# Middle layers: hats of two norms moved from POOL to DVE, and one high part and one feed-forward pair from ACT to DVE

**Trace summary.** One profiled execution on the slowest core, in us unless ns is written; L12 is line 12 of the kernel. 1 busy time (PEld: TensorE's weight loads), 2 busy tenths in 40 slices (PEclk: granted clock), 3 DMA queues, 4 the chain that ended last, 5 costly groups with the idle time before them and its releaser, 6 DMA issues. The chain is left out here.

```text
span 3476.2 us, 81973 instructions
## 1 busy us (share of the span) xinstructions
PE 3076.5 (89%) x28275; PEld 2675.0 (77%) x28400; DVE 1980.9 (57%) x4082; ACT 1959.7 (56%) x7922; POOL 1653.2 (48%) x2002
## 2 busy tenths in 40 slices
PE   7999998699999998458999999998999999848887
PEld 5999997489999998346888888887888888746664
DVE  2455544344444444236777777778777777625665
ACT  2444443234444444236777777777777777626775
POOL 1233323114444454503666666666666666652444
PEclk8999999899999999669999999999999999978998
DMA  2222221311111110312222222233111111122321
GB/s 102 62 72 67 78 72 37 139 34 37 52 51 51 51 44 26 118 51 64 83 71 66 65 70 61 85 102 107 60 49 56 59 59 55 32 76 67 101 86 56
DMA packets 218094, 232.77 MB, mean 67 GB/s; under 512 B 41920, under 2 KB 183232, under 8 KB 215360
## 3 DMA queue, kind: packets, MB, share of 16 engines
q1 hardware_dynamic: 217920, 230.49, 21.0%
HBM read 148.57 MB, written 65.01 MB: 61 GB/s over the span
## 5 line engine op out<-in xcount | busy, mean ns | idle before, releaser
L1735 ACT ACTIVATE middle_stage<-middle_psum,middle_neg_max 128x128 f32<-128x128 f32 x2048 | 727.7, 387 | 358.0 <-DVE middle_neg_max L1715 357.6
L1735 ACT ACTIVATION_READ_ACCUMULATOR middle_stage<-middle_psum,middle_neg_max 128x1 f32 x2048 | 462.6, 226 | 0.0
L1715 DVE TENSOR_REDUCE middle_neg_max<-middle_psum 128x4 f32<-128x512 f32 x512 | 336.8, 679 | 61.8 <-PE middle_psum L1678 61.7
L1689 PE MATMUL middle_psum<-middle_eye,middle_stage 128*128 128x128 f32 x2048 | 320.9, 280 | 19.3 <-DVE middle_p_turned_odd L1721 9.4
L1689 PEld LDWEIGHTS middle_psum<-middle_eye,middle_stage 128*128 128x128 f32 x2048 | 231.8, 142 | 70.8 <-issue 46.2
L1637 POOL COPY middle_inverse_row<-middle_inverse 128x128 f32<-128x128 f32 x256 | 68.5, 297 | 380.0 <-DVE middle_inverse L1604 345.8
L1802 POOL TENSOR_SCALAR middle_n_z<-middle_n_z,middle_n_moments,middle_n_rstd 128x256 f32<-128x256 f32 x192 | 234.7, 1229 | 20.3 <-POOL middle_n_rstd L1797 20.3
L536 POOL TENSOR_TENSOR cross_ff_hidden_lo<-cross_ff_relu,cross_ff_hidden_hi 128x256 fp32r<-128x256 f32 x128 | 101.2, 792 | 278.6 <-DVE cross_ff_hidden_hi L531 278.6
L1917 POOL TENSOR_TENSOR middle_ff_hidden_lo<-middle_ff_relu,middle_ff_hidden_hi 128x256 fp32r<-128x256 f32 x256 | 184.1, 740 | 56.6 <-DVE middle_ff_hidden_hi L1911 56.6
L97 PE MATMUL middle_psum<-middle_n_yt_hi,middle_w_lo 128*128 128x256 f32 x640 | 195.1, 305 | 14.7 <-DVE middle_n_yt_lo L1849 10.0
L1721 DVE COPY middle_p_turned_odd<-middle_psum 128x512 f32<-128x512 f32 x256 | 174.5, 682 | 34.6 <-PE middle_psum L1689 34.5
(11 more groups left out here) (341 smaller groups left out, 10870.1 us busy)
## 6 DMA issues: line engine op xcount, KB each, us to landing
middle_stage<-middle_a_k SPq DMA_DIRECT2D x1024, 16.0 KB, 1.8
middle_xt_hi<-x_hi SPq DMA_DIRECT2D x32, 256.0 KB, 2.7
middle_xt_lo<-x_lo SPq DMA_DIRECT2D x32, 256.0 KB, 3.0
middle_ct_hi<-context_hi SPq DMA_DIRECT2D x32, 256.0 KB, 2.9
middle_ct_lo<-context_lo SPq DMA_DIRECT2D x32, 256.0 KB, 3.1
middle_x_rows<-x_rows SPq DMA_DIRECT2D x32, 256.0 KB, 2.7
middle_mask_flags<-flags SPq DMA_DIRECT2D x128, 64.0 KB, 1.9
x_rows<-middle_n_z SPq DMA_DIRECT2D x32, 256.0 KB, 2.2
```

The costliest lines, as they stand in the source:

```text
L1689: ins = pe.transpose(banks.psum[:, TURN_BANK, x * SEQ:(x + 1) * SEQ], self.sh.p_wide[:, 4 * b + t, x, :], self.sh.eye[:])
L1715: dve.tensor_reduce(self.sh.neg_max[:, 4 * b + t, :], psum[:, SCORE_BANKS[t], :].rearrange("p (x k) -> p x k", x=4), AX_X, ALU.max, negate ...
L1735: ins = act.activation(self.sh.p_wide[:, 4 * b + t, x, :], psum[:, SCORE_BANKS[t], x * SEQ:(x + 1) * SEQ], ACT.Exp, bias=self.sh.neg_max[: ...
```

**Starting point.**

| | before |
|---|---|
| time, median of 3 | 3469.91 us |
| profiled execution, its own time | 3477.88 us |
| its span | 3476.2 us |
| PE busy | 3076.5 us, 89% |
| DVE busy | 1980.9 us, 57% |
| ACT busy | 1959.7 us, 56% |
| POOL busy | 1653.2 us, 48% |
| granted clock of PE, mean | 0.957 |
| 1800 to 2200 us: one POOL hat, 128x256 | 1229 ns |
| 2000 to 2100 us: PE / DVE / ACT / POOL busy of 100 us | 94 / 72 / 74 / 64 |

**Reference program.**

```python
sa = _mha(x, x, x, tgt_mask, ...)              # 16 heads of 16
x = _ln(x + sa, ln1_g, ln1_b)                  # first norm
ca = _mha(x, enc_output, enc_output, memory_mask, ...)
x = _ln(x + ca, ln2_g, ln2_b)                  # second norm
ff = jax.nn.relu(x @ ff_w1 + ff_b1) @ ff_w2 + ff_b2
x = _ln(x + ff, ln3_g, ln3_b)                  # third norm

def _ln(x, g, b):
    m = jnp.mean(x, axis=-1, keepdims=True)
    v = jnp.var(x, axis=-1, keepdims=True)
    return (x - m) * jax.lax.rsqrt(v + LN_EPS) * g + b
```

**Modification.** In the second step (x1) and in the fourth (y1) POOL makes the variance and the reciprocal root of a norm and DVE the two hats, behind its first turned copy. There DVE also takes the second turned copy before the third maximum. In the fourth step DVE also makes the high part of the first norm's columns, which ACT made, and evicts the third feed-forward pair (m = 4) from PSUM with bias and ReLU, which ACT did. The third norm's hat stays on POOL.

```diff
+    def pool_rstd(self, pool, r):
+        pool.wait_ge(self.moments_ready.sem, self.moments_ready.at(r, B2))
+        pool.sem_inc(self.gate.sem, 1)
+        pool.tensor_scalar(self.variance[:], self.moments[:, :, 1], EPS, None, ALU.add) \
+            .then_inc(self.var_made.sem, 1)
+        pool.wait_ge(self.var_made.sem, self.var_made.at(r, 1))
+        pool.tensor_tensor(self.rstd[:], self.variance[:], self.sh.minus_half[:, 0:B2], ALU.pow) \
+            .then_inc(self.rstd_made.sem, 1)
+
+    def dve_hat(self, dve, r):
+        dve.wait_ge(self.rstd_made.sem, self.rstd_made.at(r, 1))
+        dve.sem_inc(self.gate.sem, 1)
+        for b in range(B2):
+            dve.tensor_scalar(self.z[:, b, :], self.z[:, b, :], self.moments[:, b, 0:1],
+                              self.rstd[:, b:b + 1], ALU.subtract, ALU.mult) \
+               .then_inc(self.hat_ready.sem, 1)
...
+    def dve_hi(self, dve, r):
+        dve.wait_ge(self.turned_ready.sem, self.turned_ready.at(r, 1))
+        dve.tensor_copy(self.yt.hi[:], self.y[:]).then_inc(self.hi_ready.sem, 1)
...
+    def dve_relu(self, dve, r, psum, m):
+        dve.wait_ge(self.hidden_in_psum.sem, self.hidden_in_psum.at(r, m // 2 + 1))
+        for i in range(2):
+            dve.tensor_scalar(self.relu[:, (m + i) % FF_SLOTS16, :], psum[:, EV_BANK, i * T2:(i + 1) * T2],
+                              self.b1[self.stream.of(r)][:, m + i:m + i + 1], 0.0, ALU.add, ALU.max) \
+               .then_inc(self.hidden_ready.sem, 1)
@@ ACT, fourth step
                     norm1.act(act, r, psum)
-                    norm1.act_hi(act, r)
                 exp(y1_next, 2)
-                if ok(-2):
-                    ff.act_relu(act, Back(r, 2), psum, 4)
                 exp(y1_next, 3)
@@ DVE, second step
                 maximum(x1[2], 0)
                 turned(x1[1], 0)
+                if ok(-2):
+                    norm2.dve_hat(dve, Back(r, 2))
                 maximum(x1[2], 1)
+                turned(x1[1], 1)
                 maximum(x1[2], 2)
-                turned(x1[1], 1)
                 maximum(x1[2], 3)
@@ DVE, fourth step
                 maximum(y1[2], 0)
                 turned(y1[1], 0)
+                if ok(0):
+                    norm1.dve_hat(dve, r)
                 maximum(y1[2], 1)
+                turned(y1[1], 1)
                 maximum(y1[2], 2)
-                turned(y1[1], 1)
                 maximum(y1[2], 3)
                 norm(y1[0])
                 turned(y1[1], 2)
                 if ok(0):
+                    norm1.dve_hi(dve, r)
                     norm1.dve_lo(dve, r)
+                if ok(-2):
+                    ff.dve_relu(dve, Back(r, 2), psum, 4)
                 turned(y1[1], 3)
@@ POOL, second step
-                    norm2.pool_hat(pool, Back(r, 2))
+                    norm2.pool_rstd(pool, Back(r, 2))
@@ POOL, fourth step
-                    norm1.pool_hat(pool, r)
+                    norm1.pool_rstd(pool, r)
```

**Estimate beforehand.** The prediction took PE to bound the middle layers, 94% busy. It summed 0.85 us (fourth step) and 0.05 us (second step) to 0.9 us a round, 29 us over 32 rounds, giving 3441 us, range 3422 to 3462.

**After the run.** Run time went down by 1.2%.

The kernel with the change takes 3429.59 us (median of 4 runs, 3427.62 to 3435.44) against 3470.3 us for the kernel before beside it (median of 4, with the three runs above): ratio 0.9881, 95% interval 0.9861 to 0.9901. That is 40.7 us less. The range held it; the likeliest case (3441 us) was 11 us too slow.

A forecast was written before the change was run, and what follows sets the result against it.

The forecast's parts named there:

- the likeliest case: Whole kernel: the predicted time of 3441 us, 29 us or 0.8% less; chance 0.83 of faster by over 0.2%.
- Only PE's waits count, 32 times over: Middle layers: PE is 94% busy, so only shortening its waits shortens the 47.3 us round, 32 times over.
- The hat of the fourth step: Fourth step: transposes start 0.7 us earlier, but the norm's activations move only from 1874.85 to 1874.7; about 0.1 us gained.
- The wait before the scores goes: Fourth step: PE's 0.76 us wait a round for the last exponential before the next scores goes.
- the fourth step's sum: Fourth step: the hat's 0.1 us and the wait before the scores together give 0.85 us a round.
- ACT loses 0.62 us (the high part) and 0.85 us (the pair): Fourth step, ACT: without these two pieces the last exponential ends about 1.5 us earlier.
- In the second step an earlier hat mostly moves the stall to the low part: Second step: the first feed-forward product still waits for the low part of 1.42 us; 0.05 us counted.
- DVE goes to about 78% busy: DVE: some 2.7 us more work a round, from 72% busy; gaps in the fourth step, so nothing charged.
- The way by which the time was to end on the other side: DVE's late turned copies cost PE 0.6 us more a round than it gains: 3489 us; slower by over 0.2%, chance 0.09.

**Why the prediction was right, and where its sum was short.**

The main cause of the gain is ACT's relief in the fourth step of a middle round. PE is the bound of these layers, 94% busy before and 96% after, and it had waited 0.76 us in each round for the last exponential of that step before it could overwrite the scores. With the high part and the feed-forward pair off ACT, that wait is gone. With these two moved and both hats left on POOL, the fourth step fell from 12.08 to 11.12 us and the kernel took 3443.98 us, 0.9912 of the kernel before (each ratio here is to the kernel before as measured beside that kernel, 3470.3 to 3475.0 us); with all of the change the step takes 10.87 us and the kernel 3429.59 us, 0.9881. 32 rounds of 1.21 us are 38.7 us, and 40.7 us were measured (34 to 48 by the interval).

- **Only PE's waits count, 32 times over.** This held. PE's busy time is 3076 us before and after, and 39.4 of the 42.5 us between the spans lie in 31 rounds.
- **The hat of the fourth step gives about 0.1 us and not its 0.7 us wait, because ACT cannot start the norm's activations before its spread is done** (the spread is ACT's copy of the turned reciprocals out of PSUM). The mechanism held, as the activations stand behind the spread in ACT's order, and the size was short. With the hats alone on DVE the step fell by 0.25 us and the kernel took 3460.35 us (0.9957), though all of the waits for them had gone; PE then waited 0.6 us for the norm's activations. With the full change the norm's transposes began 0.84 us earlier in the step, its activations only 0.31 us earlier. The prediction let the activations start at the end of the spread as the profile shows it. The trace shows the activation before that end: the spread ran from 1868.36 to 1868.76 and the activation began at 1868.61.
- **The wait before the scores goes, 0.76 us.** It went, and a little more with it: from the third norm's transposes to the scores 0.60 us are left of 1.41, which is 0.81 us. The same relief brought 0.16 us that the sum did not have; by so much the third norm's transposes began earlier in the kernel with both hats left on POOL. Before, ACT took up the feed-forward pair only behind four exponentials, and the PSUM bank that the pair and the transposes share came free later. In both kernels the transposes began 0.13 us after the pair's eviction had ended. So the failed step is the fourth step's sum, 0.85 us a round, which measured 1.21: the hat gave 0.25 us where 0.1 was counted, and ACT's relief 0.96 us where 0.76 was counted.
- **ACT loses 0.62 us (the high part) and 0.85 us (the pair), so the last exponential ends 1.5 us earlier.** It began 1.72 us earlier in the step, and 1.41 us earlier with the hats left on POOL. But the sum hides that the two pieces are unlike. With the hats on DVE and both pieces on ACT the step took 11.83 us. Without the pair's move, the high part's 0.62 us shortened it by 0.18 us: ACT came sooner to the pair and stood idle 0.37 us, since the pair has to wait for PE's product (3454.8 us, 0.9944). With the pair on DVE and the high part on ACT the step took 11.10 us, 0.73 us less than with both on ACT (3441.71 us, 0.9901). A piece of work that waits for another engine, in front of work that is ready, costs its engine its length and the wait: with the pair alone put back on ACT the last exponential began 1.31 us later than in the full change, for a pair of 0.84 us. The step lost less, 0.78 us, as the exponential had ended before PE needed it.
- **In the second step an earlier hat mostly moves the stall to the low part** (the low part of the second norm's result, which the first feed-forward product reads). It gained 0.01 us of the 0.05 counted. With that step put back as it was the kernel took 3432.69 us, and its ratio was the same 0.9881. PE reached the first feed-forward product sooner and waited 0.65 us for DVE's low part. This began earlier beside POOL's residual add and grew from 1.42 to 1.78 us. The add stood at the same place of the step in both kernels (8.1 us), and the low part ended 0.55 and 0.54 us behind it, 9.9 us into the step. With only that add moved into a gap of POOL, the low part took 0.69 us, the step 0.52 us less and the kernel 3419.59 us (0.9828). Whether the hat's move is worth something once the add is out of the way was not run.
- **DVE goes to about 78% busy, and nothing is charged for it.** It is 80.3% busy from 2000 to 2100 us, and the hats took 0.74 us a pair, as counted from the 0.71 us of two like operations. The way by which the time was to end on the other side was that DVE's turned copies come late behind the hats, and PE waits for them 0.6 us a round more than it gains. This wait is there but small: 0.3 us a round, in the second step. It cost nothing in the full change, whose second step is as long as before, since PE has to wait for the low part behind it in any case.

On DVE and POOL the Trainium skill, "SBUF — State Buffer", section "Who interferes with whom", says that a DVE instruction with two SBUF inputs contends with a GpSimd instruction that reads SBUF. The traces agree: the low part reads two SBUF tiles and took 1.78 us with the add beside it and 0.69 us without.

**What to carry to other kernels.**

Before taking a wait away, follow the work behind it to the next thing that has to be ready: two waits of the same 0.7 us, each for a norm's hat, were worth 0.25 us in one step and nothing in the other. On an engine that works in program order, move first the piece that waits for another engine and stands in front of ready work (0.85 us long, worth 0.73 us here); a shorter piece ahead of it buys in good part idle time (0.62 us long, worth 0.18 us). When an operation takes twice as long in one place as in another of the same shape, look at what the neighbour engine runs at that moment.

**What the runs showed of the hardware.**

- DVE's subtraction of 128x512 from two SBUF tiles took 0.69 us alone. Beside POOL's add of 1.29 us it took 1.78 us and ended 0.54 us after the add (1894.79 against 1894.25 us): it was held up for 1.09 of the 1.24 us in which both were under way. The add took 1.29 us beside it and 1.28 us where the subtraction was elsewhere.
- The same two hats, each 128x256 with two operations and per-partition scalars, took POOL 2.44 us and DVE 0.74 us.
- An ACT copy of 128x256 from PSUM is shown with 0.40 us, but the next activation began 0.25 us after its start. A chain of work on ACT is better counted from start to start.
